# Turning float32 features before taking their signs, zero products on TensorE at the start, and a new split of the first layer's side work

**Profiler page.** One profiled execution on the slowest core, in us unless ns is written; L12 is line 12 of the kernel. 1 busy time (PEld: TensorE's weight loads), 2 busy tenths in 40 slices (PEclk: granted clock), 3 DMA queues, 4 the chain that ended last, 5 costly groups with the idle time before them and its releaser, 6 DMA issues. The chain is left out here.

```text
span 488.0 us, 5657 instructions
## 1 busy us (share of the span) xinstructions
PE 471.8 (97%) x1903; PEld 310.2 (64%) x1903; DVE 353.9 (73%) x766; ACT 231.5 (47%) x404; POOL 176.6 (36%) x175
## 2 busy tenths in 40 slices
PE   5989999999999999999999999999999999999994
PEld 4989955455555578887544444554556645878882
DVE  4589889999984599839332963892853299699994
ACT  5666529991877653333333631351342366343200
POOL 1412152461523138934100631460431055356641
PEclk9999999999999999999999999999999999999999
DMA  8775130000354100000000000000000000000001
GB/s 295 231 231 159 41 116 0 0 0 1 114 193 150 33 1 1 0 1 1 1 0 0 0 1 0 1 1 0 1 0 1 0 1 1 0 12 21 24 21 38
DMA packets 8147, 20.67 MB, mean 42 GB/s; under 512 B 976, under 2 KB 4708, under 8 KB 8120
## 3 DMA queue, kind: packets, MB, share of 16 engines
q1 hardware_dynamic: 6840, 18.75, 11.7%
q0 software_dynamic: 464, 0.79, 0.9%
q10 hardware_dynamic: 816, 0.79, 0.5%
HBM read 18.94 MB, written 1.39 MB: 42 GB/s over the span
## 5 line engine op out<-in xcount | busy, mean ns | idle before, releaser
L1450 PE MATMUL psum<-QT,xT 128*128 128x512 f32 (+3 forms) x264 | 108.5, 542 | 0.0
L412 POOL TENSOR_TENSOR es<-es,ST 128x512 f32<-128x512 f32 (+3 forms) x60 | 75.0, 1251 | 51.2 <-ACT ST L606 49.5
L601 ACT ACTIVATE ST<-psum 128x512 f32<-128x512 f32 (+3 forms) x66 | 36.1, 547 | 86.8 <-DVE rm L951 77.6
L1450 PEld LDWEIGHTS psum<-QT,xT 128*128 128x128 f32 (+1 forms) x264 | 47.7, 186 | 40.4 <-issue 34.0
L951 DVE TENSOR_TENSOR rm<-psum,rm 128x512 f32<-128x512 f32 (+3 forms) x60 | 37.4, 624 | 38.7 <-PE psum L1450 38.4
L362 POOL TENSOR_TENSOR rstd<-veps,nhalf 128x1 f32<-128x1 f32 (+1 forms) x44 | 29.9, 679 | 87.9 <-DVE veps L743 87.8
L1564 PE MATMUL psum<-Wh,ST 128*128 128x256 f32 (+3 forms) x242 | 55.1, 380 | 0.0
L1494 PE MATMUL psum<-ST,Wh 128*128 128x512 f32 (+3 forms) x132 | 54.5, 542 | 0.0
L1262 PE MATMUL psum<-eb,x_all 128*128 128x512 f32 (+3 forms) x132 | 51.9, 542 | 0.0
L606 ACT ACTIVATE ST<-ST 128x512 f32<-128x512 f32 (+3 forms) x66 | 37.9, 579 | 28.3 <-DVE ST L973 25.7
L1226 PE MATMUL psum<-adjT,x_all 128*128 128x512 f32 (+3 forms) x132 | 50.4, 542 | 0.0
(11 more groups left out here) (166 smaller groups left out, 762.5 us busy)
## 6 DMA issues: line engine op xcount, KB each, us to landing
adj_rows<-in_adj_dram SPq DMA_DIRECT2D x10, 677.0 KB, 5.1
rows<-in_adj_dram SPq DMA_DIRECT2D x10, 677.0 KB, 4.0
out_dram<-xs SPq DMA_DIRECT2D x10, 128.0 KB, 1.7
x_all<-in_x_dram SPq DMA_DIRECT2D x2, 512.0 KB, 6.7
W<-in_L_gnn_W_stack_dram SPq DMA_DIRECT2D x2, 512.0 KB, 5.7
adj_rows<-in_adj_dram SPq DMA_DIRECT2D x1, 338.5 KB
rows<-in_adj_dram SPq DMA_DIRECT2D x1, 338.5 KB
w0n<-in_L_gnn_weight_dram ACTq DMA_DIRECT2D x1, 256.0 KB, 5.1
```

The costliest lines, as they stand in the source:

```text
L412: nc.gpsimd.tensor_tensor(es[0:r, g % 2, 0:w], es[0:r, g % 2, 0:w], buf(g)[0:r, j, 0:w], ALU.add)\
L601: nc.scalar.activation(buf(g)[0:r, j, 0:w], psum[0:r, SB[n % 3], 0:w], ACT.Copy).then_inc(st_ready.sem, 1)
L1450: last = nc.tensor.matmul(psum[0:r, SB[n % 3], 0:w], xT[l][:, k, j * P:j * P + r], QT[:, k, c0:c1], start=(k == 0), stop=(k == KD - 1))
```

**Timings so far.**

| | before |
|---|---|
| median of 3 runs | 487.82 us (487.76 to 487.89) |
| profiled execution, its own time | 489.84 us |
| span of its profile | 488.0 us |
| TensorE busy | 471.8 us, 97% |
| VectorE busy | 353.9 us, 73% |
| ScalarE busy | 231.5 us, 47% |
| GpSimd busy | 176.6 us, 36% |
| granted TensorE clock, mean | 0.998 |

**Computes.**

```python
x = _layernorm(x + relu(adj @ (maximum(sign(x), 0) @ sign(weight).T)))        # here
x = _layernorm(x + attention_layer(x, adj, ...))    # exp(-leaky_relu(scores)) where adj != 0
x = _layernorm(x + ((adj != 0) @ (x @ W + b)) / deg[:, None])
x = _layernorm(x + gat_layer(gat_layer(x, W[0], adj), W[1], adj))             # softmax * adj
```

**Change tried.** TensorE first multiplies a tile of zeros nine times into a bank that nothing reads. The features are turned in float32 straight from where they were loaded, and VectorE compares them with zero on the way out of PSUM, two banks per group of tiles. The copies of `xw` go to ScalarE except one, and the PSUM banks are dealt out anew. GpSimd subtracts the third group (384 columns) of each tile's lower halves. ScalarE applies the first norm, with a scale and a bias that VectorE prepares. The last row tile is turned, copied and subtracted at 74 columns. GpSimd issues its small loads later.

```diff
--- before.py
+++ after.py
@@ -55,7 +55,10 @@
     RING = 6
     MASKS = 6
     PARTS = 3
-    XW = [6, 7, 3, 4, 5, 6]
+    WARM = 9
+    LOW = 2
+    XW = [0, 1, 2, 5, 0, 1]
+    XT = [3, 6, 3]
     CB = [6, 7, 0, 1, 6, 7, 0, 1, 6, 7, 6]
     QB = [(0, 1), (2, 3), (5, 0), (0, 1), (0, 1), (2, 3)]
     SB = [0, 1, 4]
...
-            pool.wait_ge(x_in[BANKS_T - 1].sem, 48)
+
+            def low_group(i):
+
+                pool.wait_ge(adjT_banks_read.sem, BANKS_T * (i + 1))
+                r = kk(i)
+                k0, k1 = grp(LOW)
+                nc.gpsimd.tensor_tensor(lo[:, i % PARTS, k0:k1, 0:r], adjT[:, k0:k1, i * P:i * P + r], hi[:, i % PARTS, k0:k1, 0:r],
+                                        ALU.subtract).then_inc(lo_ready_pool.sem, 1)
+
+            low_group(0)
             pool.dma_start(a_b[:, :], a_sa.partition_broadcast(P).rearrange("p a d -> p (a d)")).then_inc(a_in.sem, 16)
-            pool.wait_ge(adjT_turned.sem, 2 * BANKS_T)
+            low_group(1)
+            pool.wait_ge(consts_ready.sem, 2)
+
+            def rsqrt(nm, i):
+                r = kk(i)
+                pool.wait_ge(nm.var_ready.sem, i + 1)
+                nc.gpsimd.tensor_tensor(rstd[0:r, i % 4, :], veps[0:r, i % 4, :], nhalf[0:r, :], ALU.pow)\
+                    .then_inc(nm.rstd_ready.sem, 1)
+
+            for i in range(T):
+                rsqrt(NA, i)
+                if i + 2 < T:
+                    low_group(i + 2)
...
-            def adj_evac(i):
+            def adj_evac(i, groups=range(BANKS_T)):
+                r = kk(i)
                 if i >= PARTS:
                     act.wait_ge(agga_done.sem, i - PARTS + 1)
-                for g in range(BANKS_T):
+                for g in groups:
                     k0, k1 = grp(g)
                     act.wait_ge(adjT_turned.sem, i * BANKS_T + g + 1)
-                    src = bank((i % 2) * BANKS_T + g, 0, (k1 - k0) * P).rearrange("p (k n) -> p k n", n=P)
-                    nc.scalar.activation(adjT[:, k0:k1, i * P:(i + 1) * P], src, ACT.Copy)
-                    nc.scalar.activation(hi[:, i % PARTS, k0:k1, :], src, ACT.Copy).then_inc(adjT_banks_read.sem, 1)
-
-            adj_evac(0)
+                    src = bank((i % 2) * BANKS_T + g, 0, (k1 - k0) * P).rearrange("p (k n) -> p k n", n=P)[:, :, 0:r]
+                    nc.scalar.activation(adjT[:, k0:k1, i * P:i * P + r], src, ACT.Copy)
+                    nc.scalar.activation(hi[:, i % PARTS, k0:k1, 0:r], src, ACT.Copy).then_inc(adjT_banks_read.sem, 1)
+
+            adj_evac(0, (0, 1))
             act.wait_ge(w0T_ps.sem, 1)
-            nc.scalar.activation(w0T[:, :, :], bankb(7)[:, 0:KD * D].rearrange("p (k n) -> p k n", k=KD),
+            nc.scalar.activation(w0T[:, :, :], bankb(5)[:, 0:KD * D].rearrange("p (k n) -> p k n", k=KD),
                                  ACT.Copy).then_inc(w0T_ready.sem, 1)
+            adj_evac(0, (2,))
 
             def xw_evac(n):
 
@@ -453,25 +470,27 @@
                 nc.scalar.activation(xw[:, t0:t1, :], bank(XW[n], 0, (t1 - t0) * D).rearrange("p (t n) -> p t n", n=D), ACT.Copy)\
                     .then_inc(xw_ready_act.sem, 1)
 
-            for g in range(BANKS_T):
-                t0, t1 = grp(g)
-                act.wait_ge(pos_ps.sem, g + 1)
-                nc.scalar.activation(posT[:, :, t0 * P:t1 * P],
-                                     bankb(3 + g).rearrange("p (k n) -> p k n", k=KD)[:, :, 0:(t1 - t0) * P],
-                                     ACT.Copy).then_inc(posT_ready.sem, 1)
-                if g == 1:
-                    xw_evac(1)
+            for n in range(4):
+                xw_evac(n)
             act.dma_start(Wsa[:, :, :], w_sa.rearrange("(k p) n -> p k n", p=P)).then_inc(wsa_in.sem, 16)
-            xw_evac(3)
             xw_evac(5)
+            def apply_a(i):
+                r = kk(i)
+                act.wait_ge(nmr_ready.sem, i + 1)
+                nc.scalar.activation(x_all[0:r, i, :], vbuf[0:r, i % 4, :], ACT.Identity, bias=nmr[0:r, i % 4, :],
+                                     scale=rstd[0:r, i % 4, :]).then_inc(NA.x_ready.sem, 1)
+
             for i in range(1, T):
                 adj_evac(i)
+                if i >= 2:
+                    apply_a(i - 2)
                 if i == 4:
                     act.wait_ge(ubc_ps.sem, 1)
                     nc.scalar.activation(ubc[:, :, :], bank(0).rearrange("p (h n) -> p h n", h=2), ACT.Copy).then_inc(ubc_ready.sem, 1)
                 if i == 1:
                     act.dma_start(Wg[:, :, 0:D], w_gcn.rearrange("(k p) n -> p k n", p=P)).then_inc(w_in.sem, 16)
-
+            apply_a(T - 2)
+            apply_a(T - 1)
...
+            nc.vector.memset(dots[:, 0, 0:P], 0.0).then_inc(zeros_ready.sem, 1)
...
             def lower_bits(i, groups=range(BANKS_T)):
+                r = kk(i)
                 for g in groups:
                     k0, k1 = grp(g)
                     dve.wait_ge(adjT_banks_read.sem, BANKS_T * i + g + 1)
-                    last = nc.vector.tensor_tensor(lo[:, i % PARTS, k0:k1, :], adjT[:, k0:k1, i * P:(i + 1) * P], hi[:, i % PARTS, k0:k1, :],
-                                                   ALU.subtract)
-                    if g == BANKS_T - 1:
+                    last = nc.vector.tensor_tensor(lo[:, i % PARTS, k0:k1, 0:r], adjT[:, k0:k1, i * P:i * P + r],
+                                                   hi[:, i % PARTS, k0:k1, 0:r], ALU.subtract)
+                    if g == LOW - 1:
                         last.then_inc(lo_ready.sem, 1)
 
             def positive(g):
                 t0, t1 = grp(g)
-                dve.wait_ge(x_in[g].sem, 48 if g == BANKS_T - 1 else 16)
-                nc.vector.tensor_scalar(pos[:, t0:t1, :], x_all[:, t0:t1, :], 0.0, None, ALU.is_gt).then_inc(pos_ready.sem, 1)
+                for k in range(KD):
+                    dve.wait_ge(x_turned.sem, KD * g + k + 1)
+                    nc.vector.tensor_scalar(posT[:, k, t0 * P:t1 * P], bank(XT[g] + k, 0, (t1 - t0) * P), 0.0, None, ALU.is_gt)\
+                        .then_inc(posT_ready.sem, 1)
 
             positive(0)
+            lower_bits(0, range(0, 1))
             positive(1)
             positive(2)
-            lower_bits(0)
-            for t0 in range(0, T, 4):
-                t1 = min(t0 + 2, T)
-                dve.wait_ge(xw_ps.sem, t0 // 2 + 1)
-                nc.vector.tensor_copy(xw[:, t0:t1, :], bank(XW[t0 // 2], 0, (t1 - t0) * D).rearrange("p (t n) -> p t n", n=D))\
-                    .then_inc(xw_ready.sem, 1)
-            lower_bits(1)
+            dve.wait_ge(xw_ps.sem, 5)
+            nc.vector.tensor_copy(xw[:, 8:10, :], bank(XW[4]).rearrange("p (t n) -> p t n", n=D)).then_inc(xw_ready.sem, 1)
+            lower_bits(0, range(1, LOW))
+            lower_bits(1, range(0, LOW))
...
+                if i >= 4:
+                    dve.wait_ge(NA.x_ready.sem, i - 3)
...
+            def shift_a(i):
+                r = kk(i)
+                dve.wait_ge(NA.rstd_ready.sem, i + 1)
+                nc.vector.scalar_tensor_tensor(out=nmr[0:r, i % 4, :], in0=mv[0:r, i % 4, 0:1], scalar=-1.0, in1=rstd[0:r, i % 4, :],
+                                               op0=ALU.mult, op1=ALU.mult).then_inc(nmr_ready.sem, 1)
...
-                norm_apply(NA, i, vbuf[0:kk(i), i % 4, :])
+                shift_a(i)
                 if i + 2 < T:
-                    lower_bits(i + 2, range(1, BANKS_T))
+                    lower_bits(i + 2, range(1, LOW))
             left_dot(T - 2)
...
+            pe.wait_ge(zeros_ready.sem, 1)
+            for _ in range(WARM):
+                nc.tensor.matmul(bank(7, 0, P), dots[:, 0, 0:P], dots[:, 0, 0:P], start=True, stop=True)
             pe.wait_ge(ident_ready.sem, 2)
 
             def adj_turn(i):
+                r = kk(i)
                 if i == FULL:
                     pe.wait_ge(adj_in_tail.sem, 32)
                 else:
                     pe.wait_ge(adj_in[i % 3].sem, 16 * (i // 3 + 1))
                 for g in range(BANKS_T):
                     k0, k1 = grp(g)
-                    if i == 1:
-                        pe.wait_ge(xw_ready.sem, 3 if g == 2 else 2)
-                        pe.wait_ge(xw_ready_act.sem, 2)
+                    if i == 1 and g == 2:
+                        pe.wait_ge(xw_ready_act.sem, 4)
                     if i == 6 and g == 0:
                         pe.wait_ge(ubc_ready.sem, 1)
                     if i >= 2:
                         pe.wait_ge(adjT_banks_read.sem, (i - 2) * BANKS_T + g + 1)
                     for k in range(k0, k1):
-                        last = nc.tensor.transpose(bank((i % 2) * BANKS_T + g, (k - k0) * P, (k - k0 + 1) * P),
-                                                   adj_rows[:, i % 3, k * P:(k + 1) * P], ident[:, :])
+                        c = (k - k0) * P
+                        last = nc.tensor.transpose(bank((i % 2) * BANKS_T + g, c, c + r), adj_rows[0:r, i % 3, k * P:(k + 1) * P],
```

(50 more changed lines are left out.)

**Predicted.** TensorE was taken to set the pace up to about 59 us, its savings in the first 60 us reaching the end. Opening 2.2, row 4's wait 1.0 and last row 0.2 sum to 3.4 us, so 484.4 us, range 482.3 to 487.0.

**Outcome.** The edit hardly moved the run time (-0.37%).

| | before | after |
|---|---|---|
| median of 6 runs | 487.86 us (487.76 to 488.17) | 486.15 us (485.79 to 486.17) |
| ratio after / before | | 0.9963 (95% interval 0.995 to 0.9975) |
| profiled execution, its own time | 489.84 us | 486.16 us |
| its span | 488.0 us | 484.0 us |

The medians are 1.7 us apart, the two profiled executions 3.7 us. The profiled execution of before stood 2.0 us above its own median; the one of after did not. That is the key to this case.

What follows compares the result with a forecast made beforehand.

Steps and rivals of the forecast that it cites:

- The start of the sum: Opening: the first aggregation, at 16.86 us in the kernel before, would start at about 14.7, 2.2 us less.
- The zero products bring the full pace forward: Opening: full pace from 5.33 us; first transposes save 1.2 us, about 0.5 counting, and products on signs about 1.5.
- The late features cap the opening: Opening: last features landing near 10.3 us, and six VectorE operations taking signs from PSUM, cap the gain.
- The wait for row 4's lower halves shrinks by 1.0 us: Steady part: about 1.0 of TensorE's 1.28 us wait goes, as GpSimd takes 384 columns and the norm's last step leaves VectorE.
- GpSimd has room: Steady part: GpSimd can take its new work, the 384-wide part, 0.55 us; no separate gain given.
- The steady gain of 1.2 us in all: Steady part: 1.0 us from TensorE's wait for row 4 plus 0.2 from the narrower last row.
- The narrower last row: Steady part, last row tile: its smaller width saves some 0.2 us.
- ScalarE has room: Steady part: ScalarE can take its new work; no separate gain given.
- The other way out, a pace that stays halved and 488.6 us: Opening: pace halved up to 15 us, 22 float32 transposes at 0.23 us each, some 2 us more; no separate chance given.

**Why the prediction was right in its direction and twice too large.**

**The main cause of the outcome.** The change gained 1.7 us (487.86 to 486.15). The larger part, 1.4 us, is in the aggregations of the first layer (43.42 to 41.99 us): work was moved off VectorE, the lower halves are ready sooner, and TensorE waits less for them. The other 0.7 us is in the opening: TensorE starts the first aggregation at 14.22 instead of 14.93 us, since it turns the features without waiting for their signs and does so at full pace. About 0.4 us of these 2.1 comes back as time outside the profiled span. The 14.93 and the 43.42 are from a second profile of the kernel before, whose span of 486.2 us is that of its ordinary executions.

**The start of the sum: this is the step that failed.** The prediction took the first aggregation of the kernel before at 16.86 us, as its profiled execution showed, and forecast 14.7, a gain of 2.2 us. The 14.7 was nearly right (14.22 measured), the 16.86 was not typical.
```profile
10.00:12.00 2.00, 1.90 (x13) 1.00 1.02 401
```

```profile
10.00:12.00 2.00, 1.40 (x17) 1.00 1.03 406
```

More matmuls in less busy time at the same granted clock. The warning stood in the table of before: the profiled execution took 489.84 us and the median was 487.82. Of 41 later executions of that program seven took 489.1 us or more. The Trainium skill, page "TensorE: Matmul & The Clock Gate", section "What's actually happening", says that TensorE's clock is halved by default until activity releases it, and that the window by which this is judged is "free-running — it doesn't reset when your kernel starts"; the two profiles of one program agree with a moment that moves from one execution to the next, near 8.4 us in one and near 14.7 us in the other.

**The zero products bring the full pace forward.** Right, and worth 1.4 us in the changed kernel: without them it takes 487.58 us, and 16 float32 transposes run in 3.33 us, 0.2 us each instead of 0.11. The full pace came later than forecast, near 6.5 us and not with the first adjacency rows at 5.33, so the first 11 transposes took 2.00 us and not 1.40. Without the zero products the changed kernel starts the first aggregation at 15.73 us, later than the kernel before with its usual 14.93. But the zero products alone, put into the kernel before, brought 0.2 us (487.78 against 487.98, a ratio with a 95% interval of 0.9983 to 1.0003, so perhaps nothing): there TensorE waits for VectorE to take signs of features that have just landed, 0.9 us once. The two parts need each other: the turning takes VectorE out from ahead of TensorE, the zeros make it cheap. The runs set the zeros apart from the rest of the new opening; that within this rest the turning counts, and not the new copies of `xw` and the new banks, is argued from the rows and not shown. The prediction added 0.5 and 1.5 us for the faster pace as if the kernel before always ran its opening slowly; its other 0.2 us of the 2.2 had no term of its own.

**The late features cap the opening.** Right: with the change TensorE waits 0.32 us for the second group of features, and the products on signs still start only at 9.7 and 11.3 us. Between two variants that differ only in when GpSimd sends a small load, and in which those features landed at 8.4 and at 10.6 us, the first aggregation moved by as much, from 14.36 to 16.57 us.

**The wait for row 4's lower halves shrinks by 1.0 us.** Its size was off: it went from 1.30 to 0.77 us. The claim that failed is that GpSimd has room. It has the time, but it held VectorE up: its subtraction took 1.0 us where VectorE takes 0.55, and at row 4, while it ran, VectorE's `nmr` (the norm's bias, one column, 0.15 us in the other rows) lasted 0.95 us and ended with it. One row later the next aggregation came 0.5 us later behind its transposes than usual (1.62 against 1.12 us), 0.1 us after GpSimd's part was done. With this subtraction put back on VectorE and all else as changed, the wait at row 4 is 0.39 us, the loss one row later is gone, the aggregations take 40.89 us instead of 41.99 and the kernel 485.31 us instead of 486.15, at most 0.3 us of it because the first adjacency tile was there earlier. The Trainium skill, page "SBUF — State Buffer", section "SBUF: two separate sides", describes a port pair that VectorE and GpSimd share as "an **exclusive lock**, not a bandwidth split", for VectorE operations with two SBUF inputs or in a two-port mode; the trace agrees, since `nmr` reads two SBUF operands, and it and the subtraction both ended at 30.8 us.

**The steady gain of 1.2 us in all.** Measured 1.4, for other reasons in part. The prediction did not count that the aggregations of rows 2 and 6 would follow their transposes after 1.12 instead of about 1.46 us, 0.3 us gained each, nor that the last two aggregations would take 5.29 instead of 5.71 us, as TensorE no longer waits for the last lower halves. The narrower last row brought the 0.2 us forecast: its 11 transposes are followed by the next aggregation after 0.90 us instead of 1.12. Against this stand the 0.5 us lost behind row 4. With the norm left on VectorE and GpSimd subtracting, the aggregations take 42.03 us, the same gain; with the norm on ScalarE and the subtraction left on VectorE they take 40.89 us, a gain of 2.5. Either move relieves VectorE, and the norm's does so without blocking anybody. No run has both on VectorE, so how much of either gain the narrower last row brings is not shown.

**ScalarE has room.** In the trace yes. But the kernels with the norm on ScalarE have 2.1 to 2.2 us between the time of an execution and its span (486.16 and 484.0; 485.21 and 483.1), those with it on VectorE 1.8 us (485.61 and 483.8; 487.99 and 486.2). Why is open; no run looked outside the span.

**The other way out, a pace that stays halved and 488.6 us,** did not happen. Without the zero products, the case closest to it, the kernel took 487.58 us, since the pace rose near 11 us and not at 15.

**What to carry to other kernels.**

Set the profiled execution's own time beside the median before reading a row: 489.84 against 487.82 us meant that 2 us of the rows were not in the kernel as it is timed, and a second profile finds them. Dummy products pay where TensorE's own work then sets the pace (1.4 us here), and hardly where it waits for data (0.2 us). Before handing GpSimd a share of VectorE's two-input work, add what it blocks: it freed 0.55 us a tile on VectorE, and with the work back on VectorE the kernel was 0.84 us faster, at most 0.3 of that by data that were there earlier.

**What the runs showed that I had not expected.**

- One program, two openings: it starts its first aggregation at 14.93 or at 16.86 us, 7 of 41 executions taking 489.1 us or more. The six of the kernel after lie within 0.4 us, the ten of the kernel before with zero products within 0.7. But zero products do not rule slow executions out: with the third group on VectorE and the small load sent early, two of ten took 488.9 us where the median is 487.4. What those two did differently was not profiled.
- TensorE reached its full pace after transposes alone. In the second profile of before the pace doubled near 8.4 us, inside the first eight transposes of the signs, and the second eight took 0.62 us at 9.49, ahead of any product. The Trainium skill, page "TensorE: Matmul & The Clock Gate", section "Part 4: PE-mode transpose", says that transposes do not count as activity in the same way; this trace differs, and the measurement decides.
- One small broadcast load of GpSimd, sent at 1.9 us instead of at 9.5 us, went with features that came at 10.6 instead of 8.4 us, and cost 2.1 us (487.37 against 485.31 us).
- TensorE had the first adjacency tile at 5.04 us in the three variants that move work back to VectorE and at 5.22 to 5.39 in all other profiles. The cause is open.
